# First projections of cross attention moved into the last batch of self attention, with another fill and another output wait

**Trace summary.** The page is one execution under the profiler, slowest core; times in us unless marked ns, Lnnn a source line. Parts: engine busy times, 40 slices in busy tenths (PEclk is TensorE's granted clock), DMA queues, the critical chain, the costliest instruction groups (busy, mean ns, idle before and its releaser), DMA issues.

```text
span 1163.1 us, 20141 instructions
## 1 busy us (share of the span) xinstructions
PE 1113.6 (96%) x6904; PEld 986.4 (85%) x6904; DVE 536.7 (46%) x2002; ACT 545.2 (47%) x1342; POOL 223.6 (19%) x231
## 2 busy tenths in 40 slices
PE   4899999899999999999999999999999999999897
PEld 4899998798888888888888888888888888888785
DVE  3467777545344343434342434343343434343584
ACT  4687877434444444434443434434443434344412
POOL 5444544231010101010110101010101010111052
PEclk9899998899999999999999999999999999999999
DMA  3400100032020110101020202020211101000001
GB/s 138 158 10 11 47 2 2 28 137 78 1 77 25 52 58 18 59 18 59 18 72 5 77 0 77 0 77 1 75 35 41 59 18 59 18 23 1 1 2 72
DMA packets 16600, 49.63 MB, mean 43 GB/s; under 512 B 2480, under 2 KB 4912, under 8 KB 16048
## 3 DMA queue, kind: packets, MB, share of 16 engines
q1 hardware_dynamic: 16272, 44.93, 11.4%
q0 software_dynamic: 288, 4.19, 0.9%
HBM read 47.02 MB, written 2.10 MB: 42 GB/s over the span
## 4 chain that ended last, share of the span: by engine, by line
PE 88%; DVE 4%; ACT 3%; issue 3%; POOL 1%; DMA 1%; SPq 0%; ACTq 0%; POOLq 0%; DVEq 0%
PE bank L595 63%; PE bank L1238 5%; PE bank L1221 5%; PE bank L490 4%; PE bank L533 3%; PE bank L1260 3%; PE bank L1228 2%; PE bank L521 1%; DVE at_lo L1011 1%; ACT at_hi L861 1%; DMA stage<-in_wq 1%; PE bank L1298 1%; DVE sm L419 1%; POOL rot L290 0%; ACT pr L345 0%
## 5 line engine op out<-in xcount | busy, mean ns | idle before, releaser
L745 POOL TENSOR_TENSOR bm<-mask,bias 128x512 f32<-128x512 f32 x64 | 97.7, 1527 | 747.1 <-DVE nmx L999 483.9
L847 ACT ACTIVATE pr<-sm,nmx 128x128 f32<-128x128 f32 x256 | 99.8, 391 | 180.4 <-DVE nmx L999 180.2
L1011 DVE TENSOR_TENSOR at_lo<-bank,at_hi 128x512 fp32r<-128x512 f32 x64 | 44.2, 691 | 257.0 <-ACT at_hi L861 257.0
L1017 DVE TENSOR_TENSOR acc<-acc,bank 128x512 f32<-128x512 f32 x128 | 87.8, 687 | 138.9 <-PE bank L595 138.9
L840 ACT COPY v<-bank 128x256 f32<-128x256 f32 x128 | 47.8, 373 | 128.3 <-PE bank L595 77.0
L595 PE MATMUL bank<-wv_hi,cT_hi 128*128 128x256 f32 x512 | 92.5, 303 | 2.9 <-DVE wv_lo L985 2.9
L595 PE MATMUL bank<-wo_hi,at_hi 128*128 128x512 f32 x256 | 82.6, 404 | 11.1 <-DVE at_lo L1011 5.9
L595 PE MATMUL bank<-wv_lo,cT_hi 128*128 128x256 f32 x512 | 82.3, 283 | 0.0
L595 PE MATMUL bank<-wv_hi,cT_lo 128*128 128x256 f32 x512 | 82.2, 283 | 0.0
L834 ACT COPY kT<-bank 128x512 f32<-128x512 f32 x64 | 37.6, 588 | 90.7 <-PE bank L595 90.7
L419 DVE CUSTOM_DVE_ANT_0 sm<-bank,causal 128x128 f32<-128x128 f32 x256 | 58.8, 285 | 45.3 <-issue 41.8
(11 more groups left out here) (181 smaller groups left out, 2298.2 us busy)
## 6 DMA issues: line engine op xcount, KB each, us to landing
qk_raw<-in_wqk SPq DMA_DIRECT2D x32, 512.0 KB, 4.6
v_raw<-in_wv SPq DMA_DIRECT2D x16, 512.0 KB, 4.4
o_raw<-in_wo SPq DMA_DIRECT2D x16, 512.0 KB, 3.4
xT_raw<-in_xT SPq DMA_DIRECT2D x8, 256.0 KB, 2.8
acc<-in_x POOLq DMA_DIRECT2D x1, 2048.0 KB, 8.2
stage<-in_cT POOLq DMA_DIRECT2D x1, 2048.0 KB, 12.8
bias<-in_bias SPq DMA_DIRECT2D x16, 128.0 KB, 3.1
out<-acc SPq DMA_DIRECT2D x8, 256.0 KB, 2.0
```

Of the source, the lines that this page charges most:

```text
L745: nc.gpsimd.tensor_tensor(bm[:, s % 2], mask[:, HALF * (s // HG):HALF * (s // HG + 1), :], bias[:, s % HG:s % HG + 1, :].broadcast_to([P, ...
L847: e = nc.scalar.activation(pr[:, s % 2, k], sm[:, s % 2, k], ACT.Exp, bias=nmx[:, s % 2, k:k + 1], accum_out=sums[:, s % 2, k:k + 1])
L1011: nc.vector.tensor_tensor(at[1][:, s // HG, s % HG], PO[:], f32(at[0][:, s // HG, s % HG]), ALU.subtract).then_inc(s_al, 1)
L1017: nc.vector.tensor_tensor(acc[:, b], acc[:, b], PX[b % 2][:], ALU.add).then_inc(s_acc, 1)
```

**Old kernel.**

- time, median of 3: 1169.56 us (1166.43 to 1171.3)
- the profiled execution: its time / its span: 1164.94 us / 1163.1 us
- TensorE matmul (PE) busy: 1113.6 us, 96%
- TensorE weight load (PEld) busy: 986.4 us, 85%
- VectorE (DVE), ScalarE (ACT), GpSimd (POOL) busy: 536.7, 545.2, 223.6 us
- granted clock, mean of the span: 0.987

**Task.**

```python
def reference(x, ctx_4096, mask, ...):
    # self attention: 32 heads of 16, 8 key/value heads, RoPE, causal
    x = _layernorm(x + _L0_attn_ref(x, Wq, Wk, Wv, Wo), axis=-1)
    # cross attention: RMS norm of x, then 32 heads of 128 over the context, position bias, key mask;
    # attn = softmax(q k^T + bias) v;  returns x + attn @ w_out.T
    x = _layernorm(x + _L0_xattn_ref(x, ctx_4096, mask, bias, ln_weight, w_q, w_k, w_v, w_out), axis=-1)
    # y = x W_base^T + b_base + sum over 4 active experts of alpha_e * LoRA_e(x)
    x = _layernorm(x + _L0_ffn_ref(x, W_base, b_base, lora_A, lora_B, router_W, router_b, prior, active), axis=-1)
    return x
```

**Change tried.**

- Fill: batch 0's key, value and query projections are issued part by part as the split operands come in; batch 1's tokens are loaded ahead of the constants; batch 1's query projection follows its key projection directly; the stacks of batch 0 use three banks; the splitting of `wout` on ScalarE and VectorE moves from the start into t = 2.
- Join: GpSimd makes the high part of the context in four pieces at t = 8 and 9 (ScalarE made it at t = 9). The value weights of the first group come early, into the buffer of the second head's query and key weights, and these come after the last scores instead. The first query and key projections and three of the first four value projections run inside t = 9, the others behind it; the first two tiles have an order of their own (`first_tiles`).
- Groups: `output` runs head by head instead of part by part, and waits for `at_hi` and `at_lo` only before the second head's matmuls that read them.

```diff
     STACKS = (4, 5, 0, 1, 2, 3)
+    FIRST_STACK_BANKS = (TA, O0, O1, TA, O1, TA)
+
+    def stack_bank(b, k):
+
+        return FIRST_STACK_BANKS[k] if b == 0 else TA
...
-        sp.dma_start(ident[:], a["ident"]).then_inc(s_const, 16)
+        sp.dma_start(ident[:], a["ident"]).then_inc(s_ident, 16)
+        sp.wait_ge(s_xlo, 1)
+        sp.dma_start(xT_raw[:], a["xT"][1]).then_inc(s_x, 16)
         sp.dma_start(causal[:], a["causal"]).then_inc(s_const, 16)
         sp.dma_start(wout_raw, a["wout1"]).then_inc(s_o1_in, 16)
         sp.dma_start(lnw[:], a["lnw"].partition_broadcast(P)).then_inc(s_const, 16)
-        for b in range(1, B):
+        for b in range(2, B):
             sp.wait_ge(s_xlo, b)
             sp.dma_start(xT_raw[:], a["xT"][b]).then_inc(s_x, 16)
...
-            if j == 5 and live(t):
+            if j == (3 if t == 1 else 5) and live(t):
                 pool.wait_ge(s_rq, t + 1)
                 at_least(pool, s_k3lo, t)
+                at_least(pool, s_q3lo, t)
                 nc.gpsimd.tensor_tensor(rot[:], rot_a[:], rot_b[:], ALU.add).then_inc(s_rot, 1)
...
-            if j == 6 and t == 1:
+            if j == 6 and t == 2:
                 pool.wait_ge(s_wo1, 1)
                 nc.gpsimd.dma_start(acc[:], a["x"]).then_inc(s_res, 16)
                 nc.gpsimd.dma_start(stage[:], a["cT"]).then_inc(s_stage, 16)
...
-            src = TA[:].rearrange("p (h t) -> p h t", h=4)
+            src = stack_bank(b, nth - 1)[:].rearrange("p (h t) -> p h t", h=4)
...
             nc.scalar.copy(wq[0][:, 2 * i:2 * i + 2], wq_raw[:, 2 * i:2 * i + 2]).then_inc(s_whi, 1)
-        act.wait_ge(s_o1_in, 16)
-        nc.scalar.copy(wout[0][:], wout_raw).then_inc(s_whi, 1)
...
+            if j == 1 and t == 2:
+                act.wait_ge(s_o1_in, 16)
+                nc.scalar.copy(wout[0][:], wout_raw).then_inc(s_whi, 1)
...
-            if j == 4 and t == 1:
+            if j == 7 and t == 1:
+                dve.wait_ge(s_const, 32)
+            if j == 3 and t == 2:
                 dve.wait_ge(s_whi, 4)
                 nc.vector.tensor_tensor(wout[1][:], wout_raw, f32(wout[0][:]), ALU.subtract).then_inc(s_wo1, 1)
-                dve.wait_ge(s_const, 48)
...
+        def times(out, p, w, q, cs, first=False, last=False):
+
+            for c in cs:
+                ins = nc.tensor.matmul(out, xT[p][:, 0, c, :], w[q][:, c, :], start=first and c == cs[0],
+                                       stop=last and c == cs[-1])
+            return ins
+
+        def first_kv():
+            chunks = range(KC)
+            pe.wait_ge(s_whi, 1)
+            pe.wait_ge(s_xhi, 1)
+            times(KVB[:, 0:2 * KV1], 0, wkv, 0, chunks, first=True)
+            pe.wait_ge(s_wkv, 1)
+            times(KVB[:, 0:2 * KV1], 0, wkv, 1, chunks)
+            pe.wait_ge(s_xlo, 1)
+            times(KVB[:, 0:2 * KV1], 1, wkv, 0, chunks, last=True).then_inc(s_kv, 1)
+
+        def first_q():
+            halves = range(KC // 2), range(KC // 2, KC)
+            for i in range(2):
+                pe.wait_ge(s_whi, 2 + i)
+                times(QB[:], 0, wq, 0, halves[i], first=i == 0)
+                times(QB[:], 1, wq, 0, halves[i])
+            for i in range(2):
+                pe.wait_ge(s_wq, i + 1)
+                ins = times(QB[:], 0, wq, 1, halves[i], last=i == 1)
+            ins.then_inc(s_q, 1)
...
+        def first_stack(k):
+
+            m = STACKS[k]
+            if k == 0:
+                pe.wait_ge(s_k3lo, 1)
+            if k == 2:
+                pe.wait_ge(s_q3lo, 1)
+            if k == 3:
+                pe.wait_ge(s_k3T, 2)
+            if k > 3:
+                pe.wait_ge(s_q3T, k - 3)
+            four(stack_bank(0, k),
+                 [q3[:, 8 * m + 2 * i:8 * m + 2 * i + 2, :].rearrange("p h s -> p (h s)") if m < 4 else
+                  k3[:, 4 * (m - 4) + i].rearrange("p two s -> p (two s)") for i in range(4)]).then_inc(s_t3, 1)
...
-            if j == 0 and live(t):
+            if j == 0 and t == 0:
+                first_kv()
+                first_q()
+            if j == 0 and 0 < t < B:
                 pe.wait_ge(s_xlo, t + 1)
                 at_least(pe, s_v1, t)
                 at_least(pe, s_onlo, t - 3)
                 x_times(t, KVB[:, 0:2 * KV1], wkv, 0, 2 * KV1).then_inc(s_kv, 1)
-            if j == 2 and live(t):
+            if j == (0 if t == 1 else 2) and 0 < t < B:
                 at_least(pe, s_y, t - 3)
                 at_least(pe, s_rq, t)
-                if t == 0:
-                    pe.wait_ge(s_wq, 2)
                 x_times(t, QB[:, 0:D // 2], wq, 0, D // 2)
-            if j == 3 and live(t):
+            if j == (0 if t == 1 else 3) and 0 < t < B:
                 x_times(t, QB[:, D // 2:D], wq, D // 2, D // 2).then_inc(s_q, 1)
...
+            if j < 6 and t == 1:
+                first_stack(j)
+            if j < 6 and 0 < t - 1 < B:
...
-                if t - 3 == B - 1:
-                    pe.wait_ge(kT_taken, 1)
+                if t - 3 >= B - 2:
+                    pe.wait_ge(kT_taken, t - 3 - (B - 2) + 1)
```

The join, loads, GpSimd, ScalarE and VectorE:

```diff
+        first_v_raw = qk_raw[1][:].rearrange("p q c j -> p (q c j)").rearrange("p (c j) -> p c j", c=KC)
+        first_qk1_raw = v_raw[:].rearrange("p c j -> p (c j)").rearrange("p (q c j) -> p q c j", q=2, c=KC)
+        PIECES = 4
+
+        def piece(ap, k):
+
+            return ap[:, 2 * (k % 2):2 * (k % 2) + 2, k // 2 * HALF * T:(k // 2 + 1) * HALF * T]
+        cT_raw = stage[:].rearrange("p (c n) -> p c n", c=KC)
...
             load_qk(0, 0)
-            load_qk(1, 0)
+            sp.dma_start(first_v_raw, one(a["wv"], 0).rearrange("g p c j -> p (g c) j")).then_inc(s_v_in, 16)
             for n0 in ("router_b", "prior", "iota"):
                 sp.dma_start(small[n0][:], a[n0]).then_inc(e_small, 16)
             sp.dma_start(active[:], a["active"].partition_broadcast(P)).then_inc(e_act_in, 16)
             sp.wait_ge(prev_a.s_s, B * G1)
-            load_v(0)
+            sp.dma_start(first_qk1_raw, one(a["wqk"], 0)[:, :, 1].rearrange("g p q c j -> p (g q) c j"))\
+                .then_inc(s_qk_in[1], 16)
...
-            sp.wait_ge(s_clo, KC)
+            sp.wait_ge(s_clo, PIECES)
             at = 0
             for name in EXPERT_INPUTS:
                 n = a[name].shape[1]
                 sp.dma_start(stage[:, at:at + n], a[name]).then_inc(s_experts_in, 16)
                 at += n
+            sp.wait_ge(s_wqk[1], 1)
...
+            def hi_c(k):
+                if k == 0:
+                    pool.wait_ge(prev_a.s_stage, 16)
+                    pool.wait_ge(prev_a.s_q, B)
+                nc.gpsimd.tensor_copy(piece(cT[0], k), piece(cT_raw, k)).then_inc(s_chi, 1)
+
             for t in range(LAST):
                 for j in range(G1):
                     step_a(t, j)
+                    if t == LAST - 2 and j in (2, 4, 6):
+                        hi_c(j // 2 - 1)
+                    if t == LAST - 1 and j == 2:
+                        hi_c(3)
...
                     n = TILES * g + s
+                    if first and s == 0:
+                        step_a(LAST, 4)
+                        copy_q(1, 1)
+                        copy_k(1, 1)
+                        exps(0, 0, True)
+                        for b in range(HALF, HALF + 2):
+                            copy_v(b, b, None)
+                        continue
+                    if first and s == 1:
+                        exps(1, 1, True)
+                        copy_k(2, 2)
+                        step_a(LAST + 1, 2)
+                        act.wait_ge(prev_a.s_wout, B)
+                        copy_prT(0, True)
+                        copy_v(6, 6, None)
+                        copy_v(7, 7, None)
+                        at_hi(0, 0, None)
+                        copy_q(2, 2)
+                        continue
...
 
-            def hi_c(c):
-                nc.scalar.copy(cT[0][:, c, :], stage[:, c * B * T:(c + 1) * B * T]).then_inc(s_chi, 1)
+            def first_hi_v():
+                act.wait_ge(s_v_in, 16)
+                nc.scalar.copy(wv[0][:], first_v_raw).then_inc(s_wv_h, 1)
+
+            def first_hi_qk1():
+                act.wait_ge(s_qk_in[1], 16)
+                nc.scalar.copy(wqk[1][0][:], first_qk1_raw).then_inc(s_wqk_h[1], 1)
+
+            def copy_two_v(b):
+                act.wait_ge(s_v, b + 2)
+                nc.scalar.copy(v[:, b:b + 2, :].rearrange("p b n -> p (b n)"), PQ[:]).then_inc(s_vc, 2)
 
...
                     if t == LAST - 2 and j == 6:
                         hi_qk(0, 0, True)
                     if t == LAST - 2 and j == 7:
-                        hi_qk(1, 0, True)
-                    if t == LAST - 1 and j == 1:
-                        act.wait_ge(prev_a.s_stage, 16)
-                        act.wait_ge(prev_a.s_q, B)
-                    if t == LAST - 1 and j % 2 == 1:
-                        hi_c(j // 2)
+                        first_hi_v()
+                    if t == LAST - 1 and j == 2:
```

(216 more changed lines are left out.)

**Effect.** New time over old: 0.9733, so faster.

The changed kernel takes 1138.27 us (median of 4, 1134.2 to 1141.51) against 1169.58 us: a ratio of 0.9733 with a 95% interval of 0.9696 to 0.9771, 31.3 us faster, below the range of the prediction. The profiled execution took 1137.65 us, with a span of 1135.9 us; TensorE was busy for 1103.6 us of it (97%), and the mean granted clock was 0.992.

A forecast was written before the change was run, and what follows sets the result against it. TensorE was taken to set the time, with its idle and slow-clock time at fill, join and groups to be won: 4 + 7 + 8 = 19 us off 1169.6 gives 1150.6, plus 4 us kept back: 1154 us, between 1145 and 1163.

The forecast's parts named there:

- The groups: Cross-attention outputs: waits of 5.9 us for the attention result's low half and 4.9 us at "issue"; 8 of 10.8 us credited.
- The fill: Start of self attention: TensorE's waits for x's low part (9.6 us) and rotated keys (2.8 us); about 4 of 12.4 credited.
- The join: Between the two attentions: context and value-weight waits (1.4, 2.9 us) go, lost clock (5.1, 1.7 us) partly returns; 7 of 11.1 credited.
- the expected new wait for the second head's weights: At the join: weights fetched after the last scores make a new wait of some 2 us before that head's first projection.
- The recovery of the clock: At the join: part of 5.1 plus 1.7 us of lost speed comes back when projections fill the gaps.
- The 4 us kept back: Whole kernel: 4 us held back for new waits, moving the forecast from 1150.6 to 1154 us.
- the way to slower: Self attention: output-weight splitting and four context casts stall the score chain; about 1174 us with output gain missing; slower 0.05.
- the slow stretch that the prediction feared: Self attention: each score-chain stall drops the clock; three stretches like the 15 us one at 0.66 cost 15 us.

**Why the prediction was right in direction and wrong in size.**

The main cause of the measured 31.3 us is the wait at the head of the cross-attention outputs: with the new output product alone the kernel took 1150.2 us against 1168.98, 18.8 us less. The prediction expected 1154 us, summed from three credits (start of self attention, join of the two attentions, groups of cross attention) less 4 us kept back; 1138.27 us were measured. Every operand is split into a rounded high part and the low rest.

- **The groups (8 of 10.8 us credited): the mis-sized term.** The step that failed is "I credit 8 of the 10.8 us", which took the idle time shown before the outputs for the whole price of their waits. It measured 18.8 us. Each of about 30 waits cost 0.61 us (18.4 us of lead over 60 tiles) to 0.66 us (14.04 us for a tile with the wait, 13.38 us without), where the profile shows 0.39 us of idle or less. The rest lies at the edges: the matmuls that end ahead of the wait no longer overlap with the next ones (0.55 us lost between starts, of which 0.39 us is shown as idle and 0.16 us is the overlap that the same two groups of matmuls have in the tile without the wait), and the next two steps together were longer by 0.09 us. Moving the waits behind up to five matmuls in the old order gave 17.0 us, and the new order with the old wait nothing (ratio 1.0, 0.9981 to 1.0019), so it is the place of the wait and not the order of the matmuls. The Trainium skill, "Perfetto Trace Analysis", section "Tensor Engine Instruction (MATMUL, LD_WEIGHTS)", says that the profiler estimates the end of a matmul from its size instead of observing it. No run here tests that; the trace only shows that without a wait such an end lies 0.16 us behind the next start, so that the idle column and the distance between starts measure different things.
- **The fill (4 us credited): right in kind, too small.** The prediction let the first product start from the high parts alone, but priced only the 12.4 us of waits for the low part of x and for the rotated keys. The new fill alone took 1159.82 us against 1170.33, 10.5 us less (6.4 to 11.5 us by the interval). The traces show less: in the changed kernel's the first scores came 5.9 us earlier, and the lead was 6.5 us at t = 8, late in self attention; the profiled execution of the kernel before was a short one, 1164.94 us. The start gained 2 us (first matmul at 6.24 instead of 8.19 us); from there to the first scores it took 16.9 instead of 20.9 us. In this second stretch the waits that the trace names fell from 7.0 to 2.0 us, and 4.3 of the 7.0 us (for the low part of the query weights and for the copies of the transposed stacks) were not in the prediction's 12.4 us. Which part of the new fill did how much, no run separates.
- **The join (7 of 11.1 us credited): too large.** What fill and join gave together (13.1 us with the old output kept) less the fill alone leaves 2.5 us by the medians and 4.6 us by the ratios; the traces before and after give 3.8 us. From the second scores at t = 8 to tile 3 of cross attention, five traces with the old join took 101.5 to 104.1 us, two with the new one 97.7 and 98.7 us. So it gave some 3 to 6 us, and no run sizes it closer. The two waits of 1.4 and 2.9 us went, as predicted, but the expected new wait for the second head's weights came (1.7 us), and one that was not foreseen, 2.3 us for the low part of the first query and key weights, because the first projection had moved ahead to t = 9 and VectorE subtracted them only at the last step of t = 8. With that subtraction one step earlier the wait was gone, and the stretch from the output projection at t = 8 to the first cross-attention scores took 38.11 instead of 41.40 us. The recovery of the clock was real but partial: in the two profiled executions, stretches of 15 us at 0.66, 0.89 and 0.89 (8.4 us of lost speed, worked out from these clocks) became two at 0.82 and 0.96 (3.3 us).
- **The 4 us kept back, and the way to slower.** The splitting of the output weights did stall the first softmax: ScalarE's 1.90 us cast delayed an exponential, and TensorE waited 1.5 us for it at 32.6 us. In the changed kernel's trace the clock stayed at full speed behind this wait. In one execution of the changed kernel with the old output it stood at 0.50 from 34 to 57 us, and that execution took 1162.77 us, the three others 1152.29 to 1156.34 us. So the slow stretch that the prediction feared does occur, but it did not set the median. The four GpSimd casts of the context (1.04 us each) brought no wait of TensorE that the trace names.

The errors did not cancel: the groups' term was too small by 10.8 us; fill and join together gave 13.1 us where 11 us were credited, the fill more than its share and the join less; and the 4 us were held back for waits that are already inside these measurements.

**What to carry to other kernels.**

On an engine that is nearly always busy, price a repeated wait by the distance between starts of the same instruction with and without it, not by the idle column: here 0.66 us against 0.39 us, thirty times over. Put the wait behind the matmuls that do not need the late operand; here the order of the others didn't matter (ratio 1.0). Work moved earlier needs its operands earlier too: look at which engine makes the last of them, and when.

**What the runs showed of the hardware that was not expected.**

Waits put down to "issue" were the same wait as those for the low half: both vanish (5.9 and 4.9 us) when the one semaphore wait is moved, and of these waits 15 carry the one name and 14 the other.

One short wait can be followed by a long slow stretch, and not in every execution. The changed kernel with the old output and the changed kernel run the same instructions up to 60 us, and in both TensorE waits 1.54 us near 32 us. In the first, the granted clock then stood at 0.50 (1.2 GHz) from 34 to 57 us, of which the rows show a part:

```profile
30.00:35.00 5.00, 3.46 (x24) 3.07 (x23) 1.76 (x11) 4.98 (x10) 0.58 (x1) 0.88 0.01 2
35.00:40.00 5.00, 5.00 (x26) 5.00 (x25) 2.70 (x11) 1.83 (x6) 0.11 (x1) 0.50 0.00 0
40.00:45.00 5.00, 5.00 (x25) 5.00 (x26) 2.17 (x13) 2.38 (x5) 3.67 (x3) 0.50 0.23 52
```

In the second it stayed at full speed (2.4 GHz) up to 45 us, and fell only behind another wait of 1.56 us there:

```profile
30.00:35.00 5.00, 3.46 (x28) 3.07 (x28) 1.90 (x11) 4.98 (x10) 0.44 (x1) 1.00 0.01 2
35.00:40.00 5.00, 5.00 (x48) 5.00 (x47) 4.72 (x23) 3.86 (x10) 2.50 (x3) 1.00 0.00 0
40.00:45.00 5.00, 3.47 (x30) 3.12 (x28) 3.20 (x24) 4.38 (x10) 4.84 (x5) 1.00 0.48 116
```

Two more traces with the same fill have the same wait: in the one with the earlier weight split the clock was 0.50 from 35 to 38 us only, in the one with the fill alone it was 1.00 up to 45 us. What set these executions apart is open; their earlier waits already differed by fractions of a microsecond (TensorE waited 0.71 us at 13.8 us in the first, not in the second).

Executions of one kernel scatter by 8 to 10 us here (1165.51 to 1173.62 us before, 1152.29 to 1162.77 us for the changed kernel with the old output); such stretches are a likely part of that, which no run settled.
